# Layer 2 of a four-layer kernel: rows by place and probabilities move in one transfer a head with 256 columns, in place of two with 192

**Trace summary.** The page is one execution under the profiler, slowest core; times in us unless marked ns, Lnnn a source line. Parts: engine busy times, 40 slices in busy tenths (PEclk is TensorE's granted clock), DMA queues, the critical chain, the costliest instruction groups (busy, mean ns, idle before and its releaser), DMA issues. The chain is left out here.

```text
span 500.2 us, 8585 instructions; the slowest of 8 cores (488.1 to 500.2 us)
## 1 busy us (share of the span) xinstructions
PE 426.8 (85%) x2962; PEld 303.1 (61%) x2962; DVE 321.0 (64%) x804; ACT 264.6 (53%) x663; POOL 76.6 (15%) x140
## 2 busy tenths in 40 slices
PE   3899999999999799986777486966987899999994
PEld 1466757775788378985355264644763566677543
DVE  1479898999864737662957648758543757772116
ACT  2456677686656737662226657757621722215770
POOL 2114325233321103222910000000001000000000
PEclk9999999999999989998778979889897999999997
DMA  5965000000000460000288999888588580000000
GB/s 128 240 164 169 22 21 16 9 22 23 0 22 22 102 214 1 1 1 20 71 207 203 226 235 233 215 221 214 129 240 247 165 126 1 1 1 6 1 0 22
DMA packets 66904, 49.53 MB, mean 99 GB/s; under 512 B 7271, under 2 KB 62619, under 8 KB 66715
## 3 DMA queue, kind: packets, MB, share of 16 engines
q1 hardware_dynamic: 65806, 48.19, 38.0%
q10 hardware_dynamic: 864, 0.79, 0.5%
q0 software_dynamic: 192, 0.01, 0.0%
HBM read 30.81 MB, written 18.09 MB: 98 GB/s over the span
## 5 line engine op out<-in xcount | busy, mean ns | idle before, releaser
L1765 ACT ACTIVATE c_prob<-c_pS,c_low 128x128 f32<-128x128 f32 (+1 forms) x64 | 34.7, 543 | 24.6 <-DVE c_low L1669 24.4
L2263 ACT ACTIVATE d_hid<-d_pX 128x512 f32<-128x512 f32 x32 | 18.9, 598 | 44.6 <-PE d_pX L2333 44.6
L1880 PE MATMUL c_pT<-c_ident,c_prob 128*128 128x128 f32 x160 | 31.5, 299 | 3.1 <-ACT c_probT L1772 1.6
L2333 PE MATMUL d_pX<-d_xnT,wup 128*128 128x512 f32 x64 | 31.7, 608 | 1.8 <-ACT d_hid L2263 1.8
L2344 PE MATMUL d_pX<-d_wdown,d_hid 128*128 128x128 f32 x224 | 29.6, 279 | 0.0
L1021 PE MATMUL a_pG<-a_projected,a_wg 128*128 128x512 f32 x48 | 26.4, 633 | 3.5 <-DVE a_act_in L531 3.4
L1669 DVE CUSTOM_DVE_ANT_0 c_pS<-c_pS,c_rel 128x128 f32<-128x128 f32 (+1 forms) x32 | 11.6, 371 | 26.7 <-PE c_pS L1874 22.6
L2344 PEld LDWEIGHTS d_pX<-d_wdown,d_hid 128*128 128x128 f32 x224 | 27.0, 192 | 1.9 <-issue 1.0
L1898 PE MATMUL c_pT<-c_ident,c_band 128*128 128x128 f32 x64 | 11.2, 302 | 18.0 <-DMA c_band<-band_dram 17.3
L2282 ACT ACTIVATE d_probT<-d_pX 128x512 f32<-128x512 f32 (+1 forms) x48 | 20.9, 565 | 8.4 <-PE d_pX L2377 5.0
L752 ACT ACTIVATE a_prob<-a_pS,a_low 128x128 f32<-128x128 f32 (+3 forms) x32 | 16.9, 527 | 15.4 <-DVE a_low L543 15.4
(11 more groups left out here) (450 smaller groups left out, 1138.7 us busy)
## 6 DMA issues: line engine op xcount, KB each, us to landing
band_dram<-c_prob SPq DMA_DIRECT2D x32, 192.0 KB, 3.8
c_rel<-rel_dram SPq DMA_DIRECT2D x26, 192.0 KB, 4.7
rel_dram<-c_by_place SPq DMA_DIRECT2D x16, 256.0 KB, 4.2
c_band<-band_dram SPq DMA_DIRECT2D x16, 256.0 KB, 5.1
x_all<-x SPq DMA_DIRECT2D x8, 256.0 KB, 5.5
rel_dram<-a_beside SPq DMA_DIRECT2D x8, 256.0 KB, 3.8
ln_rows<-a_ln SPq DMA_DIRECT2D x8, 256.0 KB, 2.3
wup<-L_upT SPq DMA_DIRECT2D x8, 256.0 KB, 4.9
```

The source lines that it names most:

```text
L1765: act.activation(prob[:, h % 3, at_prob(n):at_prob(n) + k_of(n)], pS[:, n % SB, 0:k_of(n)], ACT.Exp, bias=low[:, n:n + 1], scale=-1.0, acc ...
L1880: last = pe.transpose(pT[:, bank_of["item", n], u * P:(u + 1) * P], prob[:, n // NT % 3, at_prob(n) + u * P:at_prob(n) + (u + 1) * P], ide ...
L2333: pe.matmul(up_bank(n), wup[:, e, c * P:(c + 1) * P], xnT[:, :], start=True, stop=True).then_inc(up_ready.sem, 1)
```

**Timings so far.**

| | us |
|---|---|
| median of 3 runs | 503.44 (499.34 to 503.53) |
| profiled execution, its own time | 501.96 |
| its span (slowest core, core 5) | 500.2 |
| spans of the 8 cores | 488.1 to 500.2 |
| TensorE busy | 426.8 |
| VectorE busy | 321.0 |
| ScalarE busy | 264.6 |
| DMA rate over the span | 99 GB/s |

**Reference program.**

```python
rel = jnp.tril(idx[:, None] - idx[None, :])
rk = embk[rel]
rv = embv[rel]
att = jnp.einsum('bhtd,bhsd->bhts', q, k) * scale + jnp.einsum('bhtd,tsd->bhts', q, rk)
att = softmax(where(causal, att, -inf))
y = jnp.einsum('bhts,bhsd->bhtd', att, v) + jnp.einsum('bhts,tsd->bhtd', att, rv)
```

**Modification.** In layer 2 the two windows, columns 0 to 191 for partitions 0 to 63 and columns 64 to 255 for partitions 64 to 127, become one window of all columns and all partitions. The events that count these transfers take their number from `WINDOWS`, the length of that list. Heads 0 to 2 read their rows by place with all columns before too, in two transfers of two tiles each; these become one transfer as well.

```diff
@@ -1395,7 +1395,7 @@
 
         def windows():
 
-            return (slice(0, P // 2), slice(0, W - P // 2)), (slice(P // 2, P), slice(P // 2, W))
+            return ((slice(0, P), slice(0, W)),)
 
         def skewed(dram, h):
 
@@ -1518,12 +1518,8 @@
                     sp.wait_ge(*of_head(rel_sent, h))
                     if h >= 3:
                         sp.wait_ge(*low_made.at(NT * (h - 2)))
-                    if h < 3:
-                        for tiles in (slice(0, NT // 2), slice(NT // 2, NT)):
-                            sp.dma_start(rel[:, h % 3, tiles, :], by_distance(h, tiles=tiles)).then_inc(rel_read[h % SLOTS].sem, 16)
-                    else:
-                        for rows, cols in windows():
-                            sp.dma_start(rel[rows, h % 3, :, cols], by_distance(h, rows=rows, cols=cols)).then_inc(rel_read[h % SLOTS].sem, 16)
+                    for rows, cols in windows():
+                        sp.dma_start(rel[rows, h % 3, :, cols], by_distance(h, rows=rows, cols=cols)).then_inc(rel_read[h % SLOTS].sem, 16)
 
                 def send_band(k):
 
```

**Outcome.** Slower: a run takes 0.87% more time than it did.

The changed kernel takes 507.37 us (median of 20 runs) against 503.23 us for the kernel before (20 runs): ratio 1.0087, 95% interval 1.006 to 1.0114, so by the ratio 4.4 us slower (0.0087 x 503.23). The forecast was 510.

The account below looks back on a forecast made before the run. Nearly full DMA engines in layer 2's attention, with TensorE held by the band's read, were the bound: about 7 us for added bytes, perhaps 1 us back from earlier issue, about 1 us lost to TensorE's clock, giving 510 us (502 to 518).

Parts of the forecast that it names:

- The bound: Layer 2's attention, about 268 to 370 us: DMA engines nearly full (0.97 busy), TensorE waiting 17.3 us for the band's read.
- The price of the bytes: Layer 2's attention: 3.8 MB more, estimated at 0.37 us of DMA time per pair, 0.75 us per head, 11 us in all.
- How they reach the end: Band's read, last in each head's burst, lands later: 9 or 10 heads times 0.75 us, about 7 us.
- the clock's term: TensorE in layer 2's attention: longer gaps lower its clock (0.50 after one), costing about 1 us.
- the term of the waits: TensorE's waits for the band's read in layer 2: 9 or 10 heads, 0.75 us longer each, about 7 us.
- What comes back from the merge: SyncE's queue in layer 2: one issue fewer per pair, 1.3 us less per head, gives back perhaps 1 us.
- The rival: Issuing, not bytes, sets when the band's read lands: some 5 us off the waits, 498 us; faster by over 1%: 0.12.

**Why the prediction was right, and which term was mis-sized.**

**The outcome and its cause.** The kernel became 0.87 per cent slower (507.37 us against 503.23), because 3.8 MB more pass through DMA engines that are already close to full in layer 2's attention, and TensorE waits for the transfer that stands last in each head's burst, the read of the band. Three measurements show it. With all 256 columns but still two transfers, each over half the partitions, the kernel took 1.0181 times the time before; with one transfer and only 192 columns, 0.9948; and with the whole change in place but the band's read issued ahead of the read of the rows by place, 0.9954.

**The bound: right.** The prediction said that the DMA engines are full and that TensorE is held by the band's read. From 290 to 315 us the engines' busy share was 0.97 in both kernels (means of the 8 cores), the waits for the band rose from 16.1 to 19.1 us (mean of the 8 cores), and the last transposes of the band came at 372.7 us and not at 366.5. Moving the band's read forward confirms the place in the queue: it brought the end back by 1.3 per cent, 6.7 us. It also shows a limit of that view, since VectorE's waits for the other transfer then rose from 2.0 to 9.7 us: the engines' total work holds the loop too.

**The price of the bytes: right in size for a single transfer.** A pair is the two transfers that became one, 29 in all. The estimate was 0.37 us of DMA time per widened pair, split into a part per packet and a part per byte. DMA time is here the DMA queue's share of the 16 engines times the span, a mean of the cores of one profiled execution. Between one transfer with 192 and one with 256 columns, 25 pairs were widened and the DMA time went from 187.3 to 197.1 us: 9.8 / 25 = 0.39 us. On the clock the two kernels lie 1.4 per cent apart, 7.0 us for those 25 pairs; the forecast had 7 us for the bytes of 29, and 1 for TensorE's clock. Where the bytes were added to halves of the partitions they cost more: from 189.8 to 206.3 us of DMA time, 16.5 / 29 = 0.57 us per pair, and 1.8 per cent or 9.1 us on the clock.

**How they reach the end: only partly as told.** The forecast let 9 or 10 waiting heads wait 0.75 us longer each, 7 us in all. The number of waits did not rise, 8.5 before and 7.9 after (means of the cores); they became longer, from 1.9 to 2.4 us each. Together they grew by 3.0 us, while the last transposes came 6.2 us later. The other half is TensorE itself: from 268 us to the last transposes it was busy 79.3 us and not 76.0, with as many matmuls recorded (816), at a granted clock of 0.88 and not 0.92 (means of the cores). So the clock's term was mis-sized as well, some 3.3 us where 1 was forecast, and the term of the waits was less than half of the 7 us. These are one execution of each kernel, 5.0 us apart in their own times (506.99 and 501.96). Four transposes of the band take 0.66 us where the granted clock is 1.00 (322 to 327 us), and 1.11 us behind the longest wait of the changed kernel, where it is 0.59 (350 to 356 us):
```profile
324.00 0.66 PE L1894 MATMUL c_pT<-c_ident,c_band 128*128 128x128 f32 x4 [1.44 <-DMA c_band<-band_dram]
...
352.47 1.11 PE L1894 MATMUL c_pT<-c_ident,c_band 128*128 128x128 f32 x4 [6.34 <-DMA c_band<-band_dram]
```
These lines are of TensorE's timeline: start, us, and in brackets the idle time before and its releaser.

**What comes back from the merge: mis-sized, and this is the term that failed.** The prediction gave it 1 us, for a band's read that is issued 1.3 us earlier per head. Measured, going from two halves to one transfer gives 1.0181 - 1.0087 = 0.94 per cent, 4.7 us, at 256 columns, and 0.5 per cent, 2.6 us, at 192. That is why the time came out 4.4 us above before and not 7 (7.0 for the bytes less 2.6, or 9.1 less 4.7), and why it lies within 1 per cent, where the prediction had put 0.58 on slower by more. What the larger gain consists of is not settled. With the same bytes in two transfers split by tiles, so that each reaches all 128 partitions, the ratio was 1.0106, and the DMA time 199.7 us against 206.3 with the split by partitions. Taken at their face, the ratios leave 0.2 per cent, 1 us, to the second transfer and 3.8 us to the halves that reach 64 partitions each, a part that the sum did not have. But the intervals overlap, and issuing a head's store and reads also became shorter, 3.6 us with the halves, 2.7 split by tiles and 2.0 merged.

**The rival.** The strongest way to the other side had the issuing decide, not the bytes, with a gain of 5 us at the end. It was wrong about the change. Issuing a head's store and reads did become shorter, from 3.1 to 2.0 us where 1.3 us less was forecast, since the band's read itself took 1.04 us to issue and no longer 0.55. With one transfer of 192 columns, where almost no bytes come with it, a gain of 2.6 us appears; whether it is the issuing that gives it was not shown.

The Trainium skill, page "DMA: Bandwidth & Descriptors", section "Rules for kernel authors", advises one 128-partition transfer in place of two to disjoint partition halves. The trace agrees at equal bytes: 1.0087 against 1.0181, and 197.1 us of DMA time against 206.3. Here the halves let each move 192 columns of 256, and leaving out those bytes was worth more than the merge: the kernel with the narrow halves is the faster one, 1 against 1.0087.

**What to carry to other kernels.**

Where the DMA share of a stage is near 1, price a merge of transfers by its bytes first: here a third more bytes in the merged ones cost 7 us and the merge itself gave back 2.6. Price TensorE's clock beside the waits: its matmuls took 3.3 us longer at the lower clock, about as much as the waits grew. Read which transfer of a burst the compute engine waits for, and put it ahead of those that are needed later: moving one issue in the program was worth more (1.3 per cent) than the whole change cost. If a transfer must be split, try a split in which each part still reaches all partitions: it gave 1.0106 against 1.0181 here, with intervals that overlap.

**What was not expected of the hardware.**

- Two transfers over 64 partitions each occupied the DMA engines longer than two over all 128 partitions with the same packets and bytes: 206.3 against 199.7 us (means of the cores, one execution each). Why was not tried.
- SyncE took 0.46 to 0.51 us for a full transfer of 512 packets, less than for a half over 64 partitions (0.60 us), but in many close bursts the fourth one took 1.24 to 1.28 us, both where that was the band's read and where it was the rows by place. For the band's read of the changed kernel the cores' medians lie between 0.71 and 1.24 us. So part of the issue time saved came back there.
- With the store alone widened the DMA time rose from 189.8 to 198.0 us for 16 heads, with the rows by place alone to 191.7 for 13, though the kernel's time rose by about the same in both (1.003 and 1.0042). The two add up to 10.1 us where both together cost 7.3, so one execution each does not show that a store costs more than a read.
